# Throwaway products on TensorE in the waits of an edge-attention loop, and one small product moved ahead of a segment sum

### What is the reference?

```python
def _L0_gnn_ref(x, Wq, bq, Wk, bk, Wv, bv, src, dst):
    q = (x @ Wq + bq).reshape(n, HEADS, DIM_OUT)      # 8 heads of 32
    k = (x @ Wk + bk).reshape(n, HEADS, DIM_OUT)
    v = (x @ Wv + bv).reshape(n, HEADS, DIM_OUT)
    scores = jnp.einsum('ehd,ehd->eh', q[src], k[dst]) / sqrt(DIM_OUT)
    m = segment_max(scores, dst)
    e = jnp.exp(scores - m[dst])
    z = segment_sum(e, dst)
    p = e / jnp.maximum(z[dst], 1e-16)
    out = segment_sum(v[src] * p[:, :, None], dst)
    return out.reshape(n, HEADS * DIM_OUT)
```

### What does the change do?

Three runs of throwaway products (6, 2 and 2 of 512 columns) enter TensorE's program in each group, ahead of `turn_scores`, `spread_bounds` and `differences`; each run first waits for a count of multiplied pairs, so that its bank is free. `row_of_ends` moves from behind the sum of the eighth slot to ahead of it.

```diff
@@ -969,6 +969,10 @@
+        def keep_busy(pe, j, h, q, count):
+            pe.wait_ge(pair_used, now(j, 4 * h + q, 8))
+            keep_warm(ps_pair(q), count)
+
         def row_of_ends(pe, j, h):
@@ -1029,15 +1033,19 @@
                 sums_of(pe, j, h, range(4, 7))
                 if more:
+                    keep_busy(pe, *more, 2, 6)
                     turn_scores(pe, *more)
                 if later:
                     places = places_of(*later)
                     keys_of(pe, *later, 0, places)
+                if more:
+                    row_of_ends(pe, *more)
                 sums_of(pe, j, h, range(7, 8))
                 if more:
-                    row_of_ends(pe, *more)
+                    keep_busy(pe, *more, 3, 2)
                     spread_bounds(pe, *more)
                     lowered_node(pe, *more)
+                    keep_busy(pe, *more, 3, 2)
                     differences(pe, *more)
```

### Where does the old version spend its time?

How to read it: one execution, slowest core, us unless ns; L and a number is a source line. 1 busy time by engine, 2 the same in 40 slices (tenths; PEclk the granted TensorE clock), 3 DMA queues, 4 the chain that set the end, 5 groups by cost and what they waited for, 6 DMA issues and landing times. The chain is left out here.

```text
span 9185.8 us, 99164 instructions
## 1 busy us (share of the span) xinstructions
PE 7065.9 (77%) x29881; PEld 4240.8 (46%) x29881; DVE 5446.8 (59%) x12509; ACT 1507.9 (16%) x4812; POOL 4514.0 (49%) x4616
## 2 busy tenths in 40 slices
PE   1477777777758888888888899888888677777774
PEld 1245555555534444445454444444444444444442
DVE  8777777777765655533333344433333666666667
ACT  0121111111110000000000055300000333333331
POOL 1014444444356766766666511366666244444440
PEclk9988888888779999999999999998988888888887
DMA  0355555555543333343333444333333533333334
GB/s 7 101 182 143 143 144 142 143 142 145 139 122 87 89 87 88 89 105 114 114 113 113 120 159 163 136 91 90 91 90 90 130 88 88 88 89 89 88 87 97
DMA packets 462326, 1016.82 MB, mean 111 GB/s; under 512 B 114227, under 2 KB 229471, under 8 KB 455158
## 3 DMA queue, kind: packets, MB, share of 16 engines
q0 software_dynamic: 240960, 702.53, 28.8%
q1 hardware_dynamic: 220854, 308.06, 10.2%
HBM read 849.27 MB, written 160.73 MB: 110 GB/s over the span
## 5 line engine op out<-in xcount | busy, mean ns | idle before, releaser
L764 PE MATMUL psum<-rows,oh 128*128 128x257 f32 (+2 forms) x8800 | 2891.2, 431 | 748.6 <-issue 334.6
L764 PEld LDWEIGHTS psum<-rows,oh 128*128 128x128 f32 x8800 | 1742.7, 211 | 1598.6 <-issue 1224.8
L862 PE MATMUL psum<-ident,ones 128*128 128x512 bf16 x8329 | 2473.2, 416 | 0.0
L771 DVE TENSOR_TENSOR acc<-acc,psum 128x264 f32 (+2 forms) x3520 | 1480.9, 421 | 1497.9 <-PE psum L764 827.8
L729 POOL DMA_INDIRECT rows<-qv_tab,src_i x880 | 875.3, 995 | 1555.5 <-PE psum L764 817.7
L729 POOL DMA_INDIRECT rows<-xh_tab,src_i x880 | 834.8, 949 | 980.8 <-PE psum L764 608.0
L862 PEld LDWEIGHTS psum<-ident,ones 128*128 128x128 bf16 x8329 | 873.9, 106 | 889.7 <-issue 263.9
L729 POOL DMA_INDIRECT rows<-h_tab,src_i x880 | 906.9, 1031 | 445.1 <-issue 236.9
L729 POOL DMA_INDIRECT rows<-hw_tab,rel_i x880 | 877.1, 997 | 421.7 <-issue 237.7
L729 POOL DMA_INDIRECT rows<-h_tab,wts x880 | 856.9, 974 | 460.5 <-issue 233.9
L771 DVE TENSOR_TENSOR kh<-kh,psum 128x257 f32 x880 | 371.5, 422 | 800.2 <-PE psum L764 467.4
(11 more groups left out here) (393 smaller groups left out, 7542.4 us busy)
## 6 DMA issues: line engine op xcount, KB each, us to landing
wts<-hots SPq DMA_DIRECT2D x220, 256.0 KB
hw_tab<-acc SPq DMA_DIRECT2D x50, 1024.0 KB, 4.0
part_tab<-rows SPq DMA_DIRECT2D x50, 512.0 KB
rows<-part_tab SPq DMA_DIRECT2D x50, 512.0 KB, 5.4
hots<-oh SPq DMA_DIRECT2D x74, 256.0 KB, 2.7
rows<-qv_tab,src_i POOLq DMA_INDIRECT x880
rows<-h_tab,src_i POOLq DMA_INDIRECT x880
rows<-h_tab,wts POOLq DMA_INDIRECT x880
```

The costliest lines, as they stand in the source:

```text
L764: nc.tensor.matmul(psum[:, banks[b % len(banks)], 0:width], oh[:, b // GROUP, b % GROUP], rows[:, b, at:at + width], start=True, stop=True ...
L771: nc.vector.tensor_tensor(to, to, psum[:, banks[b % len(banks)], 0:width], ALU.add).then_inc(acc_done, 1)
L862: nc.tensor.matmul(bank, ones[:, :].bitcast(BF16)[:, 0:P], busy, start=True, stop=True)
```

### What were the times without the change?

| | |
|---|---|
| median of three runs | 9193.03 us (9187.4 to 9195.2) |
| the profiled execution's own time | 9188.03 us |
| its span in the profile | 9185.8 us |
| first attention, `join_slots` of the first and of the 105th group in the stretch 500 to 2400 us | 623.0 and 2398.8 us, so 17.1 us from one group to the next |
| busy in the whole span | TensorE 77%, VectorE 59%, GpSimd 49%, ScalarE 16% |
| mean granted TensorE clock of the whole span | 0.889 |

### Did it help?

Change in run time: -0.5%.

| | before | after |
|---|---|---|
| median, 12 runs of each | 9191.75 us (9175.92 to 9210.59) | 9151.46 us (9102.03 to 9187.27) |
| ratio, 95% interval | | 0.995 (0.9934 to 0.9966) |
| span and mean clock of the profiled execution | 9185.8 us, 0.889 | 9140.4 us, 0.908 |
| first attention, first to last of the 110 score sums | 1866.4 us | 1812.6 us |
| one group, mean | 17.1 us | 16.6 us |

The change made the kernel 0.5% faster, 40 us, in the first attention alone: 53.8 us less there, some 8 us more elsewhere. Forecast were 143 us. The same kernel was measured twice more, on two different chips (14 and 4), beside the kernel before on each; there it was 2.0% and 2.1% faster (under the experiments). On which chip the first measurement was made is not on record. Its kernel before was 0.6 to 0.7% slower than on the chips of the experiments, so it was another chip or another condition.

The account below looks back on a forecast made before the run. No engine is full; a chain passing between VectorE and TensorE bounds the first attention's loop. Gains of 55 us (moved row) and 110 us (keys), less 22 us (six products), make 143 us: 9050 us, between 8985 and 9140 us.

Parts of the forecast that it names:

- The clock would rise from 0.83 to about 0.95: First attention: ten throwaway products fill 2.2 us of about 3.7 us idle per group, raising TensorE's granted clock to about 0.95.
- The moved row would save 0.5 us per group, 55 us, by itself: Wait ahead of the joining, 2.0 us per group: the row no longer stands behind one segment sum, saving 55 us.
- The keys' wait would fall by 1.0 us per group, 110 us: VectorE's wait for the keys, 1.5 us per group: two thirds goes as the stretch at clock 0.50 speeds up, 110 us.
- The six products barely fit their wait and cost 0.2 us per group: Ahead of the turned scores: six take 1.3 to 1.5 us in a 1.73 us wait, sometimes late, costing 22 us.
- The way to the other side: Clock does not rise: six products up to 0.9 us late per group, 99 us against 55 gained, about 9237; slower 0.06.

### Why was the prediction right in direction and wrong in size?

**The outcome and its cause.** The change was forecast 143 us faster, at 9050 us, and was 40 us faster, at 9151 us (ratio 0.995). The gain comes from the throwaway products: they raise TensorE's granted clock in the first attention from 0.83 to 0.91, and a group of slots takes 16.6 us in the mean in place of 17.1. With the throwaway products alone the kernel was 0.8% faster, measured on chip 7, and with the move of the row of ends alone it took the same time there (ratio 1.0002). The gain stayed small because two terms of the sum came out wrong: VectorE's wait for the keys fell by 0.4 us per group in place of 1.0, since the clock still fell in 64 of 109 groups, and a new wait of 0.6 us in place of 0.2 stood ahead of the scan within a slot. Nearly all of that new wait is time in which TensorE's record says that the result was there already (0.61 us per group). The same program, measured again on chips 14 and 4 (the chip of the first measurement is not on record), was 2.0% and 2.1% faster, 189 and 201 us: more than the forecast. So 143 us lies between the measurements and agrees with none.

VectorE is busy for 13.0 to 13.1 us in each group of all these traces, so the rest of a group is its waits (0.4 us of it are short gaps that are not listed, alike in all four). From the first to the last score sum:

```
us per group                        before   after   after, on chips 14 and 4
the group                           17.12    16.63   15.34    15.35
wait ahead of the joining            2.00     1.26    0.74     0.74
wait ahead of the keys' product      1.42     1.00    0.66     0.65
wait ahead of the scan in a slot     0.06     0.64    0.18     0.15
wait ahead of the scan across        0.09     0.08    0.31     0.36
wait ahead of the values' product    0.08     0.20    0.04     0.05
```

The forecast had -0.5 for the joining, -1.0 for the keys and +0.2 for the six products, together -1.3 us. Measured were -0.74, -0.42 and +0.58, and +0.12 ahead of the values' product: -0.46 of the 0.49 us by which a group became shorter.

**Why the same program gained less in the first measurement than on chips 14 and 4** is only in part shown. Two things differ. Late turned scores and rows of ends were 1.40 us per group, against 0.30 and 0.23; with the late spread bounds, which only those two have (0.30 and 0.35), it is 1.40 against 0.60 and 0.58, about 0.8 us of the 1.3 us by which a group was longer. And the recorded clock fell in 64 of 109 groups, against 41 and 37. That the lateness costs time by itself shows in the groups whose recorded clock stayed at 1.00: these took 14.90 us in the mean in the first measurement, with 0.90 us of late turned scores and rows, and 14.32 and 14.38 us on the two chips, with 0.14 and 0.16. In groups with a fall the place of the lateness made little difference: 19 groups with a clock of 0.81 or 0.82 and a row of ends 1.3 to 1.6 us late took 18.2 to 18.5 us in the first measurement, and on chip 4 ten groups with such a clock, the row on time and the spread bounds 1.2 us late took 18.1 to 18.4 us. No run separates the lateness from the falls.

**The clock would rise from 0.83 to about 0.95.** Right on chips 14 and 4 (0.95 and 0.96), and too much for the first measurement (0.91). The mechanism was right: the rows of the kernel before had the clock at 1.00 through the waits and at 0.50 just after, and four products of 0.22 us in the waits late in the group, added to the move, took the mean from 0.76 to 0.91. The Trainium skill says on its page "TensorE: Matmul & The Clock Gate", in "What's actually happening", that the engine is throttled by default and that activity lifts this; the traces here agree in so far as only the levels 0.50 and 1.00 are recorded and more work on TensorE raised the mean.

**The moved row would save 0.5 us per group, 55 us, by itself.** This step failed as it was put. The wait ahead of the joining did fall by 60 us with the move alone, but the time stayed the same: the wait for the keys was 40 us longer and the clock 0.75 in place of 0.83. The terms of the sum were taken to be independent, and they are not. With the throwaway products in place the move does pay: 0.9918 without it and 0.9796 or 0.9786 with it, though measured on different chips.

**The keys' wait would fall by 1.0 us per group, 110 us.** This term was too large everywhere: the wait fell by 0.42 us per group, some 46 us, and on chips 14 and 4 by 0.76 and 0.77 us. Here too the mechanism was right and the size was not. In groups whose recorded clock stayed at 1.00 the wait for the keys was 0.03 to 0.05 us, and in those with a fall it was 1.5 to 1.6 us, in all three traces of the change. So the term depends on how many groups escape the fall: 45 of 109 did in the first measurement, 68 and 72 on chips 14 and 4, and none in the kernel before.

**The six products barely fit their wait and cost 0.2 us per group.** The new wait ahead of the scan within a slot is 0.64 us per group in the first measurement, three times this, and 0.18 and 0.15 on chips 14 and 4. But in the mean it isn't a queue behind products that take too long: TensorE's records have the wait ahead of the turned scores still open after the six (53.4 us of it left), and in the case shown the turned scores were recorded at once, while VectorE's scan began 2.8 us after their recorded end. The six are worth having all the same: without them the ratio was 0.9838, with them 0.9786, on one chip.

**The way to the other side** (no rise of the clock, the six late at the lower level, 9237 us) had a true part: groups of over 18 us, with clocks of 0.74 to 0.82 save one in each trace, were 29 of 109 in the first measurement and 8 and 11 on chips 14 and 4. The other groups in the same trace made up for them.

**What stays open.** Why results come late while the record tells a full clock and no work, and why so much more in one measurement. The Trainium skill warns on the same page, in "Seeing it yourself", that the recorded clock events aren't fully to be trusted. That would fit, with TensorE slower than told. Two readings of the trace bear on it. None of the 81 results that came over 1 us late in the first measurement began to be late where the clock is recorded as low, but behind 48 of them, within 4 us, it is recorded to fall; in the case shown it falls to 0.50 at 1435.72 us, 0.3 us after the result. And results came in bunches. In the group of the joining at 1516.7 us the semaphores of the keys, of the row and of the eighth sum, whose products are recorded 0.3 to 0.6 us apart, were updated within 0.1 us; in the case shown those of the turned score and of the keys behind it, recorded 1.2 us apart, within 0.06 us. A plain slower clock would not bring them together. No run tells these apart.

### What carries over to other kernels?

Where TensorE waits often and shortly, its clock and its waits are one system: price a shorter wait and a fill together, since a shorter wait alone can give nothing (the move alone 1.0002; added to the fills over 1%, across chips). Check the sum against all waits of the engine that sets the pace, for a wait that goes in one place can come back in another. Look for a releaser that the profile can't name ahead of an instruction that waits for TensorE: compare its start with the recorded end of the product, for the recorded clock alone hides that loss; and do it for every such result, since the lateness moved from one to another between measurements and variants. And measure a change that works through the clock more than once and on more than one chip; here the effect was 0.5%, 2.0% and 2.1%.

### What did the runs show of the hardware that was not expected?

- One program gained 0.5% in one measurement and 2.0 and 2.1% in two others, on chips 14 and 4, with intervals about 0.3% wide. The kernel before differed by only 0.6 to 0.7% (9192 against 9127 to 9136 us). With the change, the time from the last score sum to the end was 6718 us in the first measurement and 6648 and 6655 us on chips 14 and 4, about as much more; the rest of the difference (1813 against 1672 and 1673 us) lies in the first attention.
- Results late by up to 2.8 us after the recorded end of their product, with the recorded clock at 1.00 and, in the case shown, TensorE recorded as idle. The kernel before has some too (0.33 us per group, up to 1.0 us at once). With the move alone there were nearly none (0.03); with throwaway products there were 0.45 to 1.40 us per group, and which result was late differed: with the move and four products almost only the spread bounds (0.42 of 0.46), in the first measurement of the whole none of them.
- Taking half a microsecond of wait out of the loop went with a lower clock of the stage (0.83 to 0.75, the two traces from different measurements) without any other change of TensorE's work. On one and the same chip the mean clock of the whole program went from 0.894 to 0.881.
- Groups whose recorded clock stays at 1.00 take 14.1 us at the least, and 14.3 to 14.4 us in the mean on chips 14 and 4 (14.9 in the first measurement, with late results); those with a stretch at 0.50 in it take 17.0 to 17.9 us in the mean in the three traces of the whole.
